# Spare TensorE products in four places of the first attention, in a kernel of eight layers on 8 cores

## What was changed

`stay_busy` is called with 8 in place of 6 at the start, and newly with 7 between the query products and the first half of the context products, with 4 ahead of their second half, and with 2 ahead of the key and value products. The products stand ahead of the waits, so they are issued whatever has landed. `own_context` calls `own_products` for one step only, so nothing is added there.

```diff
-WARM_START = 6
+WARM_START = 8
 WARM_TURN = [0, 0, 2, 0, 1, 1, 0, 1]
 WARM_TURNED = [5, 0, 1, 0, 1, 0, 0, 1]
 WARM_QUERIES, WARM_WEIGHTS = 1, 2
+WARM_CONTEXT, WARM_KEYS = [7, 4], 2
...
-            def own_products(dst, weights, moving, steps, ready=()):
+            def own_products(dst, weights, moving, steps, ready=(), busy=0):
                 for k in range(steps):
                     if k:
+                        stay_busy(busy)
                         for signal in ready:
                             pe.wait_ge(*signal)
...
-            def own_keys(bank, ready=()):
+            def own_keys(bank, ready=(), busy=0):
                 return own_products(lambda rows: ps[rows, bank, 0:P], lambda k, c: qd[:, k, c],
-                                    lambda k, b: ct[:, k, keys(b)], K, ready)
+                                    lambda k, b: ct[:, k, keys(b)], K, ready, busy)
...
+                stay_busy(WARM_CONTEXT[0])
                 pe.wait_ge(ld_ct[0], 16)
                 pe.wait_ge(qd_ready[0], 1)
-                own_keys(3, ready=[(ld_ct[1], 16), (qd_ready[1], 1)]).then_inc(sc_ps, 1)
+                own_keys(3, ready=[(ld_ct[1], 16), (qd_ready[1], 1)], busy=WARM_CONTEXT[1]).then_inc(sc_ps, 1)
+                stay_busy(WARM_KEYS)
                 for j in SORT_TASKS:
                     keys_values(j)
```

## The computation

```python
# first attention: x is [8, 128, 256], K_mem = V_mem = ctx_2048 [8, 128, 256], clip_k = 54
Q = (layernorm(x) @ W_qkv.T)[..., :D]
scores = coef * einsum('bsd,bnd->bsn', Q, K_mem)
scores = scores - max(scores, axis=-1, keepdims=True)
thr = top_k(scores, clip_k)[0][..., -1:]
scores = where(scores < thr, -inf, scores)
out = einsum('bsn,bnd->bsd', softmax(scores, axis=-1), V_mem)
x = x + out @ W_o.T
...
# second attention, of which only this is ready early, as it needs no x
k_raw = ctx_2048 @ Wk.T
v_raw = ctx_2048 @ Wv.T
```

## Where the time went without the edit

| what | before |
|---|---|
| median of 3 runs | 161.01 us (159.91 to 161.83) |
| profiled execution, its own time | 160.82 us |
| span of its slowest core (core 2) | 159.0 us |
| spans of cores 0 to 7 | 158.1, 155.7, 159.0, 156.5, 158.1, 157.9, 158.4, 156.1 us |
| mean granted TensorE clock, cores 2, 4 and 6 | 0.988 |
| the same, cores 0 and 5; cores 1, 3 and 7 | 1.000; 0.998 |
| TensorE busy on core 2 | 150.2 us, 94% |
| waits of TensorE for `ct`, cores 0, 2, 4, 5, 6 | 0.6, 1.6, 2.3, 0.5, 2.4 us |

### Profiler output for the unedited kernel

How to read it: one execution, slowest core, us unless ns; L and a number is a source line. 1 busy time by engine, 2 the same in 40 slices (tenths; PEclk the granted TensorE clock), 3 DMA queues, 4 the chain that set the end, 5 groups by cost and what they waited for, 6 DMA issues and landing times.

```text
span 159.0 us, 2899 instructions; the slowest of 8 cores (155.7 to 159.0 us)
## 1 busy us (share of the span) xinstructions
PE 150.2 (94%) x1049; PEld 120.5 (76%) x1049; DVE 106.5 (67%) x286; ACT 87.2 (55%) x158; POOL 32.5 (20%) x34
## 2 busy tenths in 40 slices
PE   7859999999999989999999999999999999899993
PEld 6844356677877978989866887888889977578992
DVE  1339565886669967747978699897538946755641
ACT  3005443359997966379684293946287512262630
POOL 2600314120129991000010100000000001115910
PEclk9995999999999999999999999999999999999999
DMA  4889999999999600057992029999999763000000
GB/s 97 201 297 292 266 220 351 314 304 335 312 292 289 267 10 0 4 150 262 272 325 86 0 66 332 293 232 323 329 362 391 246 167 106 6 0 0 0 0 33
DMA packets 9715, 31.13 MB, mean 196 GB/s; under 512 B 1499, under 2 KB 3558, under 8 KB 8166
## 3 DMA queue, kind: packets, MB, share of 16 engines
q1 hardware_dynamic: 9558, 30.96, 62.2%
q10 hardware_dynamic: 144, 0.00, 0.0%
HBM read 30.82 MB, written 0.13 MB: 195 GB/s over the span
## 4 chain that ended last, share of the span: by engine, by line
PE 69%; DVE 10%; DMA 10%; ACT 4%; issue 3%; SPq 2%; POOL 0%; DVEq 0%; ACTq 0%
PE ps L697 19%; PE ps L728 14%; DMA cn<-ctx_n 10%; PE ps L568 6%; PE ps L707 4%; PE ps L617 3%; PE ps L834 3%; PE ps L722 2%; PE ps L817 2%; PE ps L790 2%; PE ps L580 2%; PE ps L552 2%; PE ps L844 1%; PE ps L545 1%; DVE low_ring L1341 1%
## 5 line engine op out<-in xcount | busy, mean ns | idle before, releaser
L942 ACT ACTIVATE high_ring<-up_ring 128x1024 fp32r<-128x1024 f32 (+3 forms) x30 | 27.8, 976 | 7.2 <-DMA up_ring<-w_in 7.2
L728 PE MATMUL ps<-down_ring,ht 128*128 128x256 f32 (+2 forms) x116 | 27.8, 380 | 0.0
L1341 DVE TENSOR_TENSOR low_ring<-up_ring,high_ring 128x1024 fp32r<-128x1024 f32 (+2 forms) x24 | 26.2, 1129 | 0.0
L697 PE MATMUL ps<-high_ring,xt_h 128*128 128x512 f32 (+3 forms) x60 | 23.8, 399 | 0.0
L501 POOL TENSOR_TENSOR rstd<-var_eps,mhalf 128x1 f32<-128x1 f32 x8 | 4.7, 591 | 91.0 <-DVE var_eps L1194 80.7
L728 PEld LDWEIGHTS ps<-down_ring,ht 128*128 128x128 f32 (+2 forms) x116 | 20.7, 190 | 2.4 <-issue 0.3
L697 PE MATMUL ps<-low_ring,xt_h 128*128 128x512 f32 (+3 forms) x60 | 22.2, 372 | 0.0
L1039 ACT ACTIVATE s_act<-ps,rstd 128x512 f32<-128x512 f32 (+5 forms) x18 | 10.8, 602 | 13.0 <-PE ps L697 10.0
L697 PE MATMUL ps<-high_ring,xt_l 128*128 128x512 f32 (+3 forms) x60 | 17.4, 372 | 0.0
L519 POOL TENSOR_TENSOR low_ring<-up_ring,high_ring 128x1024 fp32r<-128x1024 f32 (+1 forms) x6 | 12.6, 2144 | 3.7 <-issue 3.7
L617 PE MATMUL ps<-kv_w,ct 128*128 128x512 f32 (+1 forms) x32 | 13.1, 546 | 0.0
(11 more groups left out here) (224 smaller groups left out, 250.6 us busy)
## 6 DMA issues: line engine op xcount, KB each, us to landing
up_ring<-w_in SPq DMA_DIRECT2D x11, 1024.0 KB, 9.6
down_ring<-w_in SPq DMA_DIRECT2D x12, 512.0 KB, 11.1
down_ring<-w_in SPq DMA_DIRECT2D x4, 384.0 KB, 10.6
up_ring<-w_in SPq DMA_DIRECT2D x2, 768.0 KB, 13.3
ct<-ctx_t SPq DMA_DIRECT2D x2, 512.0 KB, 8.0
cn<-ctx_n SPq DMA_DIRECT2D x1, 1024.0 KB, 15.3
up_ring<-w_in SPq DMA_DIRECT2D x2, 512.0 KB, 16.2
rest_w<-rest_in SPq DMA_DIRECT2D x1, 1024.0 KB, 18.5
```

The lines of the kernel that those rows point to most:

```text
L697: last = pe.matmul(dst, src[:, k, :], half(g, a, a + group.width), start=p == 0, stop=p == len(parts) - 1)
L728: last = pe.matmul(ps[:, Y_BANK, 0:D], ht[0:size, g % 2, a:a + P], down_ring[0:size, slot, c * D:(c + 1) * D], start=first and c == 0, sto ...
L942: return act.activation(dst, src, ACT.Copy)
L1341: last = dve.tensor_tensor(low_halves(g, a, b), weights(g, a, b), highs(g, a, b).bitcast(F32), ALU.subtract)
```

## Measured

Slower: a run takes 0.81% more time than it did.

The change makes the kernel slower: 161.83 us (median of 22 executions, 161.32 to 162.75) against 160.83 us (22, 159.58 to 162.43), a ratio of 1.0081 with a 95% interval of 1.0059 to 1.0104. The medians of the time are over all executions; the ratios, and the counts and medians of cores where nothing else is said, leave out executions in which one die was over 1% longer than the other at a lower clock, or which took over 1.5% longer than the fastest of the same kernel. The prediction was 160.7 us, 159.3 to 162.0 us: the time lies in the range, on the other side of before.

A forecast was written before the change was run, and what follows sets the result against it. TensorE's fixed order, waiting for the context, was taken as the bound, with later delays nearly all reaching the end. Gains and costs left the slowest core 0 to -0.6 us, taken as -0.3 us: 160.7 us, range 159.3 to 162.0 us.

The forecast's parts named there:

- The clock rises earlier: Early on TensorE: with eight spare products at the start, the next five take 1.28 instead of 2.34 us, gaining 1.1 us.
- The waits pay for the products: Thirteen new products behind the queries, 3.4 us, are paid by context waits (0.75 us, about as much again) and earlier clock.
- Keeping the clock is worth 1.2 to 1.7 us: Key and value products: 7.11 us on core 2, 6.63 us on core 4, against 5.42 us on core 0, which kept its clock.
- The sum for the slowest core: End of the kernel: 0 to -0.6 us for the slowest core, taken as -0.3 us.
- The strongest way to the other side: Clock does not rise earlier; thirteen products delay the scores by 1 to 1.7 us on cores that hardly waited; 162.3 us.
- Core 2 waits for the context by rows whatever TensorE does: Core 2, the slowest, waits for the context by rows until 19.62 us, so it gains nothing.

## Afterwards

### Why the prediction was wrong

**The main cause.** With the change TensorE works without a gap from the first transposes to the key and value products and does them at full clock, and then the granted clock falls to 0.81 from 17 or 18 us on, on some cores until about 33 us. A core so hit took 14.8 us from the context by rows to the first turn of the keys, an unhit one 12.5 us, and their spans were 159.8 and 157.5 us. The time is that of the slowest of eight cores, so a few hit cores are enough, and it went from 160.83 to 161.83 us. What brings the fall is what the key and value products switch. With zeros as their stationary side and the instructions of the change otherwise, none of 44 core pairs (0 and 1, 2 and 3, and so on) had the long spell at 0.81, and the ratio to before was 0.9999 (0.9964 to 1.0034); with zeros in the spare products alone it was 1.0076 (1.0039 to 1.0114).

**The clock rises earlier: mostly right.** The prediction had the five spare products behind the first transposes at 1.28 us in place of 2.34 us. They took 1.32 us on core 2, but 1.93 us on core 0: the rise came in the midst of them on some cores.

**The waits pay for the products: right in the outcome, with a gap in the sum.** The thirteen new spare products behind the queries took 3.3 us on core 2 (1.65, 1.09 and 0.55 us from start to the next start) for 3.4 us forecast, the context products ended at 11.7 us, as before, and the key and value products at 17.5 us, a little ahead of the 17.7 to 18.5 us forecast. The forecast payment did not add up: two waits of 0.75 us and 1.1 us from the clock are 2.6 us against 3.4 us. The two waits were 0.75 and 0.83 us, and part of the rest came from the query products, which took 1.06 us in place of 1.62 us at the earlier full clock; the prediction had no term for them.

**Keeping the clock is worth 1.2 to 1.7 us: right for those products, and the failed step.** The prediction gave this gain to TensorE with nothing against it behind those products. The key and value products of core 2 took 5.32 us in place of 7.11 us, a gain of 1.8 us. The prediction took it as settled that a clock that does not fall to half stays full. It looked for ways in which 1.00 would come too late, and had no term for a clock that falls to 0.81 when full-rate work goes on. That term is about 2 us on each core with the long spell (159.5 against 157.6 us with the change). The sum for the slowest core was 0 to -0.6 us; measured was +1.0 us between the medians, a ratio of 1.0081. The time of 161.83 us lay within the 159.3 to 162.0 us forecast, and the change within the 1% held likeliest, but neither confirms the sum, as the largest term was not in it.

**The strongest way to the other side: the wrong one.** It named a late rise and a delay of 1 to 1.7 us, 162.3 us. The clock did rise earlier, but a delay is there all the same: on one chip, with zeros in the key and value products, the cores that kept their clock ended at 157.6 us, in place of 156.8 us with the kernel before, so they lost 0.8 us where up to 0.5 us was forecast. But these were the cores that end first. In turn the cores with a stretch at half rate, 30 of 160 before at 158.1 us, were gone, a gain of 0.5 us where 0.5 to 0.8 us was forecast. Without the spell the two balance in the time within the interval around 0.9999, so a gain of 0.3 us (0.2%) is neither shown nor excluded.

**Core 2 waits for the context by rows whatever TensorE does: wrong.** Before, the products of the context by rows started at 19.62 us on core 2, behind a wait for their transfer. After, the transfer landed 10.6 us after its issue and not 15.3 us, core 2 did not wait at all, and they started at 18.17 us. One profiled execution of one core is no fixed bound for a transfer that shares its engines with others.

**What brings the 0.81.** The spell had the same share in every trace that shows it, and the data decides on it: with spare products of zeros in place of ones the kernel was slower than before by about as much (ratios 1.0076 and 1.0081, on different chips), with zeros in the key and value products it was level. In the traces these two kernels run the same products, busy for all of 18 to 28 us but for hundredths. So the data of the real products decides, and not only how busy TensorE is. The Trainium skill, "TensorE: Matmul & The Clock Gate", section "Seeing it yourself", describes this as a peak-current limiter: 13/16 of the clock once three or more cores of a die run dense matmuls, not set off by operands of only zeros or only ones. The traces agree with the share, 0.81, and with the data, where zeros on one side of the products, the stationary one, were enough. In two points they differ, and there the measurement decides: the page has the whole die fall, but cores 0 and 1 kept 0.998 while cores 2 and 3 of the same die had 0.981 and 0.982; and the page has the limit hold while the load lasts, but the spell on core 2 was over by about 33 us, and the clock was 1.00 in the windows behind 36 us with TensorE still busy for 96% of the span. That the limit is one of current no run here shows.

**What stays open.** The thirteen products behind the queries go with the long spell on die 0 (7 of 8 pairs with the thirteen alone, 0 of 8 with only the two at the start, four executions each), though with zeros in the key and value products they do not bring it by themselves. Either real products weigh more when TensorE had no gap ahead of them, or the spare products bring the cores into step, so that all do the real ones at once: they began between 9.9 and 12.3 us over the eight cores before, between 11.8 and 12.7 us after. No run here parts the two. With the thirteen alone the eight cores began between 11.8 and 14.3 us and six of them still fell to 0.81, so in that one trace a common start was not needed. Whether the data of the spare products adds to the spell is open too.

### What to carry to other kernels

Work that keeps TensorE's clock up is not free even where it only fills waits: with all eight cores at work the full rate can be taken back behind it, here 0.81 for up to 15 us against 0.50 for under 4 us. Read the granted clock of every core and every stretch, not the mean of one, as neither waits nor the busy share show it. To price such a fall of the clock, put zeros on one side of the products: here the order, shapes and number of instructions stayed, the cores ended at 157.6 us, like those that kept their clock with the change, and the loss went away. All that is worked out from such products is zero too, so look where the fall starts.

### What was not expected of the hardware

The granted clock had a third share beside 0.50 (1.2 GHz) and 1.00 (2.4 GHz), namely 0.81, and in the profile after the two cores of a pair went together: 0.981 and 0.982, 0.994 and 0.994, 0.995 and 0.995. Half rate came on single cores, as on 2, 4 and 6 before. How long the spell lasts differs by die and chip: in the profile after about 15 us on die 0 and 5 us on die 1, on another chip, with zeros in the spare products, the long one on die 1 and the short one on die 0. With zeros as the stationary side of the key and value products of the first three batches, from 12.3 to 17.6 us, and in the spare products, the spell came only behind 28 us. So the data of products decided when the clock fell, at an unchanged order of work.
